# Six more pairs of one block in plain fp32, small tables loaded in pieces, biases added in their own block

## The chip, the cores and the metric

The kernel runs on the eight cores of one Trainium2 chip, each with its own 512 of the 4096 nodes. The cores do not exchange data. The time is device microseconds (us) of the slowest core; lower is better. The engines of a core are PE (TensorE, matrix products), DVE (VectorE), ACT (ScalarE), POOL (GpSimd) and SP (SyncE, which here issues loads), and 16 DMA engines move data from the chip's memory.

## What is computed

The reference is two graph layers on a dense 4096 x 4096 matrix `adj`, cut here to what matters:

```python
h = relu(layernorm(x))
x = x + (1/(sum(adj, 1) + beta))[:, None] * (adj @ h + beta[:, None]*h) @ kernel + bias   # layer 1
h = relu(layernorm(x))                                   # layer 2 reads all rows of layer 1
messages = h @ W_msg + b_msg
gates = sigmoid((messages@W_q) @ (messages@W_k).T / scale + gate_bias) * adj * adj
updated = relu(concat([h, gates @ messages]) @ W_upd + b_upd)
return x + layernorm(updated)*ln_gamma + ln_beta
```

Layer 2 of a core's 512 rows needs the messages of all 4096 nodes, so each core computes layer 1 for all nodes and layer 2 for its own 512.

## The kernel before

**Blocks, units, chunks.** Layer 1 runs in 8 blocks of 512 nodes. For one block the whole of a 4096 x 512 slice of `adj` streams in: 8 tiles of 1 MB, each of 4 chunks of 128 neighbours. Two chunks are a *unit* `(b, k)`, `k` from 0 to 15, so a tile holds units 2q and 2q+1. Tiles are numbered through here as d0 to d7 for block 0, d8 to d15 for block 1, d16 on for block 2. Tile d lies in slot d mod 5 of the ring `adj`.

**Two ways to do a unit.** A *plain* unit (called native in the code) multiplies the fp32 tile `adj` by the fp32 copy of h in `msg`: one product for each chunk, line L396, which the trace shows as two PE instructions each. A *split* unit first has ACT copy the tile into `tile_hi` (rounded to fp32r, L619) and POOL or DVE compute `tile_lo` = `adj` - `tile_hi` (L1008 on POOL, L830 on DVE); PE then does three fp32r products for each chunk (L379, L380, L383), of which the third needs `tile_lo`. `NATIVE` says which units are plain: all of block 0, and units 14 and 15 of the others. `LO_ON_VECTOR` (block 1) and `LO_ON_VECTOR_GATED` (blocks 2 to 7) say whose `tile_lo` DVE makes; POOL makes the rest. There are five buffers of `tile_hi` and `tile_lo`.

**Order.** Every engine runs a program written out by hand: a loop over blocks and units, in which each engine has numbers for the `k` at which it does a step of the epilogue of the block before. These are, for block 0 inside block 1: PE's projection (L428, L430) at k=1; DVE's sum of degrees (`finish_degrees`, L824) at k=1 and `residual` with its layer statistics at k=5; POOL's `normaliser` at k=7; ACT's `relu` at k=11; PE's transpose at k=9, message product at k=11 (L442) and `own_update` at k=12 (L454). ACT's copies of the messages (L667, L668) have place 16, which is k=0 of block 2, behind `tile_hi` of unit 0 of block 2 and ahead of its copy of the degrees of block 1 (L634) and of `tile_hi` of unit 1. DVE also adds every unit of `adj` into `deg_ps` (L816 for the first two, L819 for the others).

**Loads.** SP issues everything on one queue. A tile's load waits until the tile five before it is done with: by PE for a plain unit, by the engine that makes `tile_lo` for a split one, and by DVE's degrees for both (`tile_done`). Between the tiles stand the eight loads of `x`, the table `rows` (bias of layer 1, `b_upd`, gamma, beta, gate bias, spread over all partitions, 256.5 KB) behind d6, and the six weight matrices (384 KB) behind d7. PE's first projection waits for the weights. POOL adds the bias of layer 1 to `x1` (`add_bias`), for the first three blocks before its first `tile_lo`, and for block b+1 at k=3 of block b after that.

Of the kernel before, what the change touches and what calls it, by code (L numbers as in the profile page):

```python
# [20 lines left out]
P = 128  # L21
N = 4096
F = 128
W = N // CORES
BLOCKS = N // W
# [4 lines left out]
UNITS = CHUNKS // PAIR  # L30
# [3 lines left out]

NATIVE = {b: range(UNITS) if b == 0 else (14, 15) for b in range(BLOCKS)}

LO_ON_VECTOR_GATED = (3, 7, 11)
LO_ON_VECTOR = (2, 5, 8, 11)  # L40


GROUPS = QUADS
# [1 line left out]
GROUP_SIZE = [QUAD] * GROUPS  # L45

X_AFTER_QUAD = {0: (1, 2), 1: (3,), 2: (4,), 3: (5,), 4: (6,), 5: (7,)}
ROWS_AFTER_QUAD = 6
WEIGHTS_AFTER_QUAD = 7


GATED_FROM = 2
# [7 lines left out]

X_STATS_AT = {1: 3, 3: 4, 5: 5, 7: 6, 9: 7}

PE_G, ACT_G_HI, DVE_G_LO = 3, 7, 11
WARM_UP = 16


# [2 lines left out]
(ACT_SUMS, ACT_DEG, ACT_RELU, ACT_TURNED, ACT_MSG, ACT_MSG_OUT, ACT_OWN, ACT_Q_HI) = 3, 0, 11, 14, 16, 18, 19, 21  # L69
(DVE_DEG, DVE_RESIDUAL, DVE_MSGT_LO, DVE_Q_LO) = 1, 5, 17, 20  # L70
POOL_RSTD = 7
POOL_BIAS, POOL_BIAS_EARLY = 3, 3
DVE_OWN = 15
ACT_DIAGONAL = 8

# [9 lines left out]
def native(b, k):  # L85
    return k in NATIVE.get(b, ())

# [6 lines left out]
def gated(b):  # L94

    return b - GATED_FROM if GATED_FROM <= b < GATED_FROM + IN_STREAM else None
# [10 lines left out]
NATIVES = [(b, k) for b in range(BLOCKS) for k in range(UNITS) if native(b, k)]  # L107
LO_VECTOR = [(b, k) for b, k in SPLIT if k in (LO_ON_VECTOR if gated(b) is None else LO_ON_VECTOR_GATED)]
LO_POOL = [u for u in SPLIT if u not in LO_VECTOR]
# [3 lines left out]
def gnn_kernel(nc, x, adj_t, weights, rows, cols, out):  # L113
    ctx = ExitStack()
    with ctx:
        def sb(name, shape, dt=F32):
            return ctx.enter_context(nc.sbuf_tensor(name, shape, dt))
# [4 lines left out]
        def sem(name):  # L122
            return ctx.enter_context(nc.semaphore(name))
# [20 lines left out]
        w_sb = sb("w_sb", [P, 6, F])  # L144
        W0, WMSG, WU_H, WU_A, WQ_T, WK_T = (w_sb[:, k, :] for k in range(6))
        rows_sb = sb("rows_sb", [P, 4 * F + 1])
        BIAS0, B_UPD, GAMMA, BETA_LN = (rows_sb[:, k * F:(k + 1) * F] for k in range(4))
# [30 lines left out]


        x_landed = [sem(f"x_landed{g}") for g in range(GROUPS)]  # L180
        w_landed = sem("w_landed")
        rows_landed = sem("rows_landed")
        cols_landed = sem("cols_landed")
# [142 lines left out]
        def group_cols(ap, g):  # L326
            return ap[:, GROUP_START[g]:GROUP_START[g] + GROUP_SIZE[g], :]
# [9 lines left out]
        @block.sync  # L337
        def _(sp):
            def tile_done(d):

                b, q = d // QUADS, d % QUADS
                for k in (2 * q, 2 * q + 1):
                    if native(b, k):
                        sp.wait_ge(native_used, NATIVES.index((b, k)) + 1)
                    else:
                        wait_lo(sp, (b, k))
                sp.wait_ge(deg_added, b * DEG_OPS + 2 * q + 1)

            def load(d, b, q):
                if d >= RING:  # L350
                    tile_done(d - RING)
                sp.dma_start(adj[:, d % RING, :, :], adj_t[b, q]).then_inc(adj_landed[d % RING], 16)

            def load_x(g):
                sp.dma_start(group_cols(x1, g), group_cols(x, g)).then_inc(x_landed[g], 16)

            load_x(0)
            for d in range(BLOCKS * QUADS):
                load(d, d // QUADS, d % QUADS)
                for g in X_AFTER_QUAD.get(d, ()):  # L360
                    load_x(g)
                if d == ROWS_AFTER_QUAD:
                    sp.dma_start(rows_sb[:, :], rows.partition_broadcast(P)).then_inc(rows_landed, 16)
                if d == WEIGHTS_AFTER_QUAD:
                    sp.dma_start(w_sb[:, :, :], weights).then_inc(w_landed, 16)
            for x_tail in range(IN_STREAM, BLOCKS):
                load(BLOCKS * QUADS + x_tail - IN_STREAM, 0, x_tail)
            for half in range(2):
                sp.wait_ge(out_ready, half + 1)
                sp.dma_start(half_cols(out, half), half_nodes(node_a, 0, half).rearrange("p a f -> p (a f)")).then_inc(  # L370
                    out_stored, 16)
            sp.wait_ge(out_stored, 32)
# [3 lines left out]
        def _(pe):  # L376
# [41 lines left out]
            def project(e):  # L418

                spare = agg_ps[:, e % 2, :]  # L420
                pe.wait_ge(sums_copied, e + 1)
                pe.wait_ge(deg_done, e + 1)
                if e == 0:
                    pe.wait_ge(w_landed, 16)
                else:
                    pe.wait_ge(msgt_split, e)
                for a in range(QUAD):
                    pe.matmul(spare[:, a:a + 1], sub(deg_sb, a), ones[:, 0:1], start=True, stop=True)  # L428
                for a in range(QUAD):
                    mm = pe.matmul(sub(scr, a), sub(agg_sb, a), W0, start=True, stop=True)  # L430
                mm.then_inc(projected, 1)
# [114 lines left out]
            for b in range(BLOCKS):  # L546
                for k in range(UNITS):
                    if k == 0:
                        add_diagonal(b)
                    neighbour_sums(b, k)  # L550
                    if b == 1 and k == PE_G:
                        pe.matmul(logit_ps[:, 0, 0:F], WQ_T, WK_T, start=True, stop=True).then_inc(g_ready, 1)
                    for e, place in epilogues(b, k):
                        epilogue(e, place)
                    for pair in gate_stage(b, k, PE_LOGITS):
                        logits(*pair)
                    for pair in gate_stage(b, k, AGGREGATE):
                        aggregate(*pair)
# [229 lines left out]
        def _(dve):  # L788
# [73 lines left out]
            def own_terms():  # L862

                dve.wait_ge(own_copied, 1)
                dve.tensor_tensor(u1[:, :, :], u1[:, :, :], B_UPD.unsqueeze(1).broadcast_to([P, QUAD, F]),
                                  ALU.add).then_inc(u1_ready, 1)
                dve.wait_ge(h2_ready, 1)
                dve.tensor_tensor(nodes(x1, 0), nodes(x1, 0), BETA_LN.unsqueeze(1).broadcast_to([P, QUAD, F]),
                                  ALU.add).then_inc(beta_added, 1)
# [26 lines left out]
            for b in range(BLOCKS):  # L896
                for k in range(UNITS):
                    if (b, k) in LO_VECTOR:
                        part_lo(b, k)
                    if b and k == DVE_DEG:  # L900
                        finish_degrees(b - 1)
                    add_degrees(b, k)
                    if b == 0 and k in X_STATS_AT:
                        x_stats(X_STATS_AT[k])
                    if b == 1 and k == DVE_G_LO:
                        dve.wait_ge(g_hi_ready, 1)
                        dve.tensor_tensor(g_lo[:, :], logit_ps[:, 0, 0:F], g_hi[:, :].bitcast(F32),
                                          ALU.subtract).then_inc(g_lo_ready, 1)
                        dve.wait_ge(rows_landed, 16)
                    for e, place in epilogues(b, k):  # L910
                        epilogue(e, place)
                    if b == BLOCKS - 1 and k == DVE_OWN:
                        own_terms()
                    for pair in gate_stage(b, k, DVE_GATE):
                        gates(*pair)
# [56 lines left out]
        def _(pool):  # L972
# [20 lines left out]
            def h_part_lo(g):  # L993
                pool.wait_ge(h_hi_ready, g + 1)
                pool.tensor_tensor(group_cols(h_lo, g), group_cols(msg, g), group_cols(h_hi, g).bitcast(F32),
                                   ALU.subtract).then_inc(h_lo_ready, 1)

            def add_bias(g):
                pool.wait_ge(h_ready, g + 1)
                here = group_cols(x1, g)  # L1000
                pool.tensor_tensor(here, here, BIAS0.unsqueeze(1).broadcast_to([P, GROUP_SIZE[g], F]),
                                   ALU.add).then_inc(bias_added, 1)
# [8 lines left out]
            for g in range(GROUPS):  # L1011
                normaliser(g, ln_group(g))
                if g >= 3:
                    h_part_lo(g - 3)
            pool.wait_ge(rows_landed, 16)
            for g in range(POOL_BIAS_EARLY):
                h_part_lo(GROUPS - 3 + g)
                add_bias(g)
            for b in range(BLOCKS):
                for k in range(UNITS):  # L1020
                    if (b, k) in LO_POOL:
                        adj_lo(b, k)
                    if k == POOL_BIAS and POOL_BIAS_EARLY <= b + 1 < GROUPS:
                        add_bias(b + 1)
                    if b > 0 and k == POOL_RSTD:
                        normaliser(LN_FIRST + b - 1, LN_BLOCK)
            for half in range(2):
# [45 lines left out]
```

## Time and profile before

| | |
|---|---|
| median of 3 runs | 323.75 us (321.9 to 323.89) |
| the profiled execution | 323.59 us, of which the slowest core's span is 321.8 us |
| spans of the eight cores | 314.6 to 321.8 us, core 2 the slowest |
| busy share of core 2's span | PE 91%, DVE 80%, POOL 80%, ACT 62% |
| bytes moved by core 2 | 78.79 MB, mean 245 GB/s |

All rows below are of core 2 in that execution, in microseconds from the start of its span. The time of the execution is 1.8 us more than the span. The busy shares are means over the whole span; which engine is waited for differs from block to block, so the rows are taken by block.

### The profile page before, as it was taken

Reading aid. Unit: us, or ns where it says so; the run is one execution under the profiler, and the core shown is the slowest. Engines: PE = TensorE matmul, PEld = TensorE weight load, DVE = VectorE, ACT = ScalarE, POOL = GpSimd, SP = SyncE. Lnnn points to the kernel's source line nnn. Section 1 sums busy time; section 2 is a strip of 40 time slices with the busy share of each in tenths; the row PEclk is TensorE's granted clock in tenths of the full one; section 3 lists DMA queues with packets and bytes.
Section 4 is the critical chain, followed back from the end, with each engine's and each line's share of the span. In section 5 each row is a group of like instructions: output and inputs, shape, how many; then the busy total and the mean of one; then the engine's idle time right before and its main releaser. Section 6 shows DMA issues by size and latency. Waiting matters only on the chain.

```text
span 321.8 us, 3764 instructions; the slowest of 8 cores (314.6 to 321.8 us)
## 1 busy us (share of the span) xinstructions
PE 293.2 (91%) x1197; PEld 207.6 (65%) x1197; DVE 257.1 (80%) x375; ACT 200.3 (62%) x294; POOL 256.3 (80%) x170
## 2 busy tenths in 40 slices
PE   7697854999997799999998999999998999999991
PEld 7342332887686566886686758875786668866651
DVE  1497836999999988798968987998799886994734
ACT  4364708185849784796539764886579746874631
POOL 2475677999899999997999979997999989970302
PEclk9999997599999999999999799999999999999997
DMA  6999999947599863999299935998599929950000
GB/s 167 281 374 253 261 330 337 285 164 275 231 235 386 323 232 125 295 354 380 56 252 363 384 145 169 335 357 319 148 299 336 348 84 314 325 235 0 3 2 33
DMA packets 13125, 78.79 MB, mean 245 GB/s; under 512 B 1584, under 2 KB 1840, under 8 KB 4656
## 3 DMA queue, kind: packets, MB, share of 16 engines
q1 hardware_dynamic: 11232, 72.23, 66.7%
q10 hardware_dynamic: 1872, 6.31, 7.0%
q8 instruction: 10, 0.16, 0.2%
q14 instruction: 11, 0.09, 0.1%
HBM read 78.27 MB, written 0.26 MB: 244 GB/s over the span
## 4 chain that ended last, share of the span: by engine, by line
PE 42%; DVE 17%; POOL 16%; DMA 15%; issue 4%; ACT 4%; SPq 1%; POOLq 0%; DVEq 0%; ACTq 0%
POOL tile_lo L1008 12%; DMA adj<-in_adj_t 10%; DVE deg_ps L819 10%; PE gate_agg_ps L487 8%; PE agg_ps L383 6%; PE agg_ps L379 6%; PE agg_ps L380 6%; PE agg_ps L396 5%; DMA x<-in_x 5%; DVE tile_lo L830 3%; ACT tile_hi L619 2%; PE scr L442 1%; PE logit_ps L379 1%; PE logit_ps L383 1%; PE logit_ps L380 1%
## 5 line engine op out<-in xcount | busy, mean ns | idle before, releaser
L1008 POOL TENSOR_TENSOR tile_lo<-adj,tile_hi 128x1024 fp32r<-128x1024 f32 x76 | 198.0, 2635 | 16.3 <-ACT tile_hi L619 16.1
L819 DVE TENSOR_TENSOR deg_ps<-deg_ps,adj 128x1024 f32<-128x1024 f32 x112 | 137.3, 1226 | 8.4 <-DMA adj<-in_adj_t 3.6
L619 ACT ACTIVATE tile_hi<-adj 128x1024 fp32r<-128x1024 f32 x98 | 101.4, 1053 | 47.0 <-PE agg_ps L383 27.9
L383 PE MATMUL agg_ps<-tile_lo,h_hi 128*128 128x512 f32 x196 | 79.3, 405 | 7.6 <-POOL tile_lo L1008 7.6
L379 PE MATMUL agg_ps<-tile_hi,h_hi 128*128 128x512 f32 x196 | 83.0, 423 | 3.2 <-ACT tile_hi L619 3.2
L380 PE MATMUL agg_ps<-tile_hi,h_lo 128*128 128x512 f32 x196 | 78.1, 398 | 0.0
L396 PE MATMUL agg_ps<-adj,msg 128*128 128x512 f32 x120 | 55.0, 597 | 7.3 <-DMA adj<-in_adj_t 7.2
L383 PEld LDWEIGHTS agg_ps<-tile_lo,h_hi 128*128 128x128 f32 x196 | 37.8, 193 | 19.8 <-POOL tile_lo L1008 12.0
L830 DVE TENSOR_TENSOR tile_lo<-adj,tile_hi 128x1024 fp32r<-128x1024 f32 x22 | 46.6, 2118 | 2.1 <-ACT tile_hi L619 2.0
L379 PEld LDWEIGHTS agg_ps<-tile_hi,h_hi 128*128 128x128 f32 x196 | 38.0, 194 | 11.9 <-issue 5.2
L380 PEld LDWEIGHTS agg_ps<-tile_hi,h_lo 128*128 128x128 f32 x196 | 37.9, 193 | 9.2 <-issue 1.9
L396 PEld LDWEIGHTS agg_ps<-adj,msg 128*128 128x128 f32 x120 | 21.8, 190 | 34.0 <-issue 21.7
L981 POOL TENSOR_SCALAR ve_sb<-mean_var_sb 128x4 f32<-128x4 f32 (+1 forms) x11 | 5.3, 482 | 26.8 <-DVE mean_var_sb L799 26.2
L605 ACT ACTIVATE msg<-x,agg_sb 128x128 f32<-128x128 f32 x32 | 13.2, 482 | 16.5 <-POOL agg_sb L991 16.5
L487 PE MATMUL gate_agg_ps<-gate_adj,msg 128*128 128x512 f32 x48 | 22.6, 592 | 0.0
L694 ACT ACTIVATE logit_ps<-logit_ps,rows_sb 128x1024 f32<-128x1024 f32 x14 | 15.0, 1074 | 5.6 <-PE logit_ps L383 5.5
L795 DVE BATCH_NORM_STATS2 agg_sb<-x 128x6 f32<-128x128 f32 x32 | 7.0, 280 | 12.9 <-DMA x<-in_x 12.8
L487 PEld LDWEIGHTS gate_agg_ps<-gate_adj,msg 128*128 128x128 f32 x48 | 9.1, 190 | 11.1 <-issue 11.0
L835 DVE TENSOR_TENSOR inv_deg<-agg_ps,cols_sb 128x4 f32<-128x4 f32 x8 | 1.3, 158 | 16.7 <-PE scr L430 12.4
L881 DVE TENSOR_TENSOR gate_adj<-gate_adj,logit_ps 128x1024 f32<-128x1024 f32 x12 | 14.5, 1210 | 0.0
L981 POOL TENSOR_SCALAR agg_sb<-agg_sb 128x4 f32<-128x4 f32 x8 | 2.8, 345 | 14.7 <-DVE agg_sb L799 14.7
L824 DVE TENSOR_TENSOR deg_sb<-deg_ps,deg_sb 128x512 f32<-128x512 f32 x8 | 5.5, 690 | 9.5 <-ACT deg_sb L634 9.5
(114 smaller groups left out, 360.1 us busy)
## 6 DMA issues: line engine op xcount, KB each, us to landing
adj<-in_adj_t SPq DMA_DIRECT2D x66, 1024.0 KB, 10.6
gate_adj<-in_adj_t ACTq DMA_DIRECT2D x12, 512.0 KB, 10.9
x<-in_x SPq DMA_DIRECT2D x8, 256.0 KB, 13.7
w_sb<-in_weights SPq DMA_DIRECT2D x1, 384.0 KB, 20.4
rows_sb<-in_rows SPq DMA_DIRECT2D x1, 256.5 KB, 18.5
out<-node_a SPq DMA_DIRECT2D x2, 128.0 KB, 1.7
cols_sb<-in_cols ACTq DMA_DIRECT2D x1, 16.5 KB, 3.4
```

The source lines that it names most:

```text
L379: pe.matmul(dst, w_hi, m_hi, start=start, stop=False)
L380: pe.matmul(dst, w_lo, m_hi, start=False, stop=False)
L383: return pe.matmul(dst, w_hi, m_lo, start=False, stop=stop)
L396: mm = pe.matmul(dst, msg[:, c, :], adj_unit(b, k)[:, i, :], start=start, stop=stop)
L487: mm = pe.matmul(gate_agg_ps[:, :], msg[:, c, :], gate_pair(x, pr)[:, i, :], start=c == 0, stop=c == CHUNKS - 1)
L605: i = act.activation(msg[:, c, :], x1[:, c, :], ACT.Relu, bias=shift[:, n:n + 1], scale=rstd[:, n:n + 1])
L619: act.activation(tile_hi[:, tile_slot(unit), :, :], adj_unit(b, k), ACT.Copy).then_inc(hi_ready, 1)
L694: act.activation(logits_of(m)[:, :, :], logits_of(m)[:, :, :], ACT.Sigmoid, bias=GATE_BIAS, scale=float(F) ** -0.5).then_inc(sig_ready, 1)
L819: dve.tensor_tensor(deg_ps[:, :, :], deg_ps[:, :, :], here, ALU.add).then_inc(deg_added, 1)
L830: dve.tensor_tensor(tile_lo[:, s, :, :], adj_unit(b, k), tile_hi[:, s, :, :].bitcast(F32), ALU.subtract).then_inc(lo_vector_ready, 1)
L881: dve.tensor_tensor(gate_pair(x, pr), gate_pair(x, pr), logits_of(m)[:, :, :], ALU.mult).then_inc(gate_ready, 1)
L1008: pool.tensor_tensor(tile_lo[:, s, :, :], adj_unit(b, k), tile_hi[:, s, :, :].bitcast(F32), ALU.subtract).then_inc(lo_pool_ready, 1)
```

## The change

Block 1 gets six more plain units (0, 1, 2, 3, 6 and 9), so that eight of its sixteen are plain. DVE makes `tile_lo` of units 5 and 10 there, in place of 2, 5, 8 and 11. The table `rows` and the weights are loaded in two pieces each: the bias of layer 1 and the first weight matrix (64 KB each) behind d7, the other five matrices (320 KB) behind d9, the rest of `rows` (192.5 KB) behind d14. POOL adds the bias of block b at k=3 of block b. The product of two weight matrices that is done once (`PE_G`) moves from k=3 to k=7 of block 1, and its two followers with it.

```diff
-NATIVE = {b: range(UNITS) if b == 0 else (14, 15) for b in range(BLOCKS)}
+NATIVE = {b: (14, 15) for b in range(BLOCKS)}
+NATIVE[0] = tuple(range(UNITS))
+NATIVE[1] = (0, 1, 2, 3, 6, 9, 14, 15)
...
-LO_ON_VECTOR = (2, 5, 8, 11)
+LO_ON_VECTOR = (5, 10)
...
-ROWS_AFTER_QUAD = 6
-WEIGHTS_AFTER_QUAD = 7
+FIRST_WEIGHT_AFTER_QUAD = 7
+WEIGHTS_AFTER_QUAD = 9
+ROWS_AFTER_QUAD = 14
...
-PE_G, ACT_G_HI, DVE_G_LO = 3, 7, 11
+PE_G, ACT_G_HI, DVE_G_LO = 7, 10, 12
...
-POOL_BIAS, POOL_BIAS_EARLY = 3, 3
+POOL_BIAS = 3
...
+                if d == FIRST_WEIGHT_AFTER_QUAD:
+                    sp.dma_start(BIAS0, rows[0:F].partition_broadcast(P)).then_inc(bias_landed, 16)
+                    sp.dma_start(W0, weights[:, 0, :]).then_inc(w0_landed, 16)
+                if d == WEIGHTS_AFTER_QUAD:
+                    sp.dma_start(w_sb[:, 1:6, :], weights[:, 1:6, :]).then_inc(w_landed, 16)
                 if d == ROWS_AFTER_QUAD:
-                    sp.dma_start(rows_sb[:, :], rows.partition_broadcast(P)).then_inc(rows_landed, 16)
-                if d == WEIGHTS_AFTER_QUAD:
-                    sp.dma_start(w_sb[:, :, :], weights).then_inc(w_landed, 16)
+                    sp.dma_start(rows_sb[:, F:4 * F + 1], rows[F:4 * F + 1].partition_broadcast(P)).then_inc(
+                        rows_landed, 16)
...
                 if e == 0:
-                    pe.wait_ge(w_landed, 16)
+                    pe.wait_ge(w0_landed, 16)
...
                     if b == 1 and k == PE_G:
+                        pe.wait_ge(w_landed, 16)
...
                 dve.wait_ge(own_copied, 1)
+                dve.wait_ge(rows_landed, 16)
...
-                        dve.wait_ge(rows_landed, 16)
...
-            pool.wait_ge(rows_landed, 16)
-            for g in range(POOL_BIAS_EARLY):
-                h_part_lo(GROUPS - 3 + g)
-                add_bias(g)
+            for g in range(GROUPS - 3, GROUPS):
+                h_part_lo(g)
+            pool.wait_ge(bias_landed, 16)
...
-                    if k == POOL_BIAS and POOL_BIAS_EARLY <= b + 1 < GROUPS:
-                        add_bias(b + 1)
+                    if k == POOL_BIAS:
+                        add_bias(b)
```

Three places in the order of instructions (line numbers of the changed kernel are a few higher than those before). First SP's queue of loads; before, from d5 on:

```order
L352 DMA adj<-in_adj_t 128x2048
L355 DMA x<-in_x 128x512
L352 DMA adj<-in_adj_t 128x2048
L363 DMA rows_sb<-in_rows 128x513
L352 DMA adj<-in_adj_t 128x2048
L365 DMA w_sb<-in_weights 128x768
L352 DMA adj<-in_adj_t 128x2048 x58
```

and after, from d6 on:

```order
L357 DMA adj<-in_adj_t 128x2048 x2
L368 DMA rows_sb<-in_rows 128x128
L369 DMA w_sb<-in_weights 128x128
L357 DMA adj<-in_adj_t 128x2048 x2
L371 DMA w_sb<-in_weights 128x640
L357 DMA adj<-in_adj_t 128x2048 x5
L373 DMA rows_sb<-in_rows 128x385
```

Ahead of d8 (the tile behind the weights before, the first of the `x2` in the middle after) 640.5 KB of tables have become 128 KB, and 320 KB stand between d9 and d10.

Second PE at the turn from block 0 to block 1 (`diagonal` is the term beta times h that opens a block, `ones,deg_sb` and `w_sb,agg_sb` are the projection of block 0); before:

```order
L396 MATMUL agg_ps<-adj,msg 128x512 x32
L414 MATMUL agg_ps<-diagonal,msg 128x128 x4
L379 MATMUL agg_ps<-tile_hi,h_hi 128x512
L380 MATMUL agg_ps<-tile_hi,h_lo 128x512
L383 MATMUL agg_ps<-tile_lo,h_hi 128x512
```

and after:

```order
L405 MATMUL agg_ps<-adj,msg 128x512 x32
L423 MATMUL agg_ps<-diagonal,msg 128x128 x4
L405 MATMUL agg_ps<-adj,msg 128x512 x4
L437 MATMUL agg_ps<-ones,deg_sb 128x1 x4
L439 MATMUL scr<-w_sb,agg_sb 128x128 x4
L405 MATMUL agg_ps<-adj,msg 128x512 x4
L388 MATMUL agg_ps<-tile_hi,h_hi 128x512
```

Units 0 to 3 need nothing but their tile now; the first product that needs ACT and POOL is that of unit 4.

Third DVE in block 1, from `finish_degrees` of block 0 to that of block 1; before:

```order
L824 TENSOR_TENSOR deg_sb<-deg_ps,deg_sb 128x512
L816 TENSOR_TENSOR deg_ps<-adj 128x1024
L830 TENSOR_TENSOR tile_lo<-adj,tile_hi 128x1024
L819 TENSOR_TENSOR deg_ps<-deg_ps,adj 128x1024 x3
L830 TENSOR_TENSOR tile_lo<-adj,tile_hi 128x1024
L819 TENSOR_TENSOR deg_ps<-deg_ps,adj 128x1024
L835 TENSOR_TENSOR inv_deg<-agg_ps,cols_sb 128x4
```

and after:

```order
L834 TENSOR_TENSOR deg_sb<-deg_ps,deg_sb 128x512
L826 TENSOR_TENSOR deg_ps<-adj 128x1024
L829 TENSOR_TENSOR deg_ps<-deg_ps,adj 128x1024 x3
L840 TENSOR_TENSOR tile_lo<-adj,tile_hi 128x1024
L829 TENSOR_TENSOR deg_ps<-deg_ps,adj 128x1024
L845 TENSOR_TENSOR inv_deg<-agg_ps,cols_sb 128x4
```

One of the two `tile_lo` ahead of the residual (`inv_deg` is its first step) has gone, and behind it one of two likewise.

## Rows read from the trace of the kernel before

**Rows 1.** Windows of core 2: length, busy time by engine, granted clock, DMA share, GB/s.

```profile
core 2: us, PE busy (x) PEld busy (x) DVE busy (x) ACT busy (x) POOL busy (x), PEclk, DMA share, GB/s
...
46.20:51.50 5.30, 1.76 (x11) 1.16 (x9) 0.69 (x1) 2.29 (x3) 1.26 (x2) 1.00 0.98 331
51.50:65.20 13.70, 12.05 (x36) 9.70 (x37) 13.41 (x13) 6.62 (x8) 13.49 (x5) 0.50 0.93 299
65.20:86.20 21.00, 20.95 (x93) 15.57 (x92) 19.82 (x26) 15.40 (x25) 19.51 (x11) 1.00 0.66 248
86.20:124.60 38.40, 34.83 (x152) 25.33 (x151) 35.74 (x40) 27.83 (x38) 37.62 (x19) 1.00 0.72 246
124.60:157.70 33.10, 33.10 (x148) 24.82 (x147) 29.23 (x37) 22.17 (x30) 30.03 (x16) 1.00 0.84 286
```

**Rows 2.** Chain that ended last, pieces from 82.9 on: start, length, what.

```profile
82.94 1.06 ACT tile_hi L619
...
84.06 6.60 POOL tile_lo L1008 x2
90.66 1.23 POOL x L1001
...
109.77 0.50 PE agg_ps L383
...
152.66 1.72 PE agg_ps L396 x4
```

**Rows 3.** Waits of PE in block 2: total, times, longest.

```profile
PE agg_ps L383 <- POOL tile_lo L1008: 3.6, 3, 1.7
```

**Rows 4.** Timeline of ACT in block 1: start, length, instruction [idle before it].

```profile
49.21 1.06 ACT L619 ACTIVATE tile_hi<-adj 128x1024 fp32r<-128x1024 f32 x1 [8.79 <-DMA adj<-in_adj_t]
...
54.34 2.00 ACT L619 ACTIVATE tile_hi<-adj 128x1024 fp32r<-128x1024 f32 x2 [0.26 <-DMA adj<-in_adj_t]
...
75.68 1.06 ACT L619 ACTIVATE tile_hi<-adj 128x1024 fp32r<-128x1024 f32 x1
80.92 0.69 ACT L667 ACTIVATE node_b<-scr,cols_sb 128x512 f32<-128x512 f32 x1 [4.18 <-PE logit_ps L454]
...
82.44 0.60 ACT L634 ACTIVATE deg_sb<-deg_ps 128x512 f32<-128x512 f32 x1 [0.25 <-DVE deg_ps L819]
```

**Rows 5.** DVE from 50.7 to 83.0 by line: count, busy, mean ns, idle.

```profile
L819 DVE TENSOR_TENSOR deg_ps<-deg_ps,adj 128x1024 f32<-128x1024 f32 x14 | 17.2, 1227 | 0.5
L830 DVE TENSOR_TENSOR tile_lo<-adj,tile_hi 128x1024 fp32r<-128x1024 f32 x4 | 8.8, 2200 | 0.0
```

**Rows 6.** Timeline of DVE: start of the residual of block 0, and what follows it.

```profile
63.81 0.15 DVE L835 TENSOR_TENSOR inv_deg<-agg_ps,cols_sb 128x4 f32<-128x4 f32 x1
...
66.57 2.47 DVE L819 TENSOR_TENSOR deg_ps<-deg_ps,adj 128x1024 f32<-128x1024 f32 x2
```

**Rows 7.** POOL from 50 to 84 by line, its `tile_lo`: count, busy, mean ns.

```profile
L1008 POOL TENSOR_TENSOR tile_lo<-adj,tile_hi 128x1024 fp32r<-128x1024 f32 x11 | 29.9, 2745 | 4.4 <-ACT tile_hi L619 4.4
```

**Rows 8.** Timeline of POOL: first step of the normaliser, and what follows it.

```profile
67.86 0.23 POOL L981 TENSOR_SCALAR ve_sb<-mean_var_sb 128x4 f32<-128x4 f32 x1
...
70.18 12.79 POOL L1008 TENSOR_TENSOR tile_lo<-adj,tile_hi 128x1024 fp32r<-128x1024 f32 x5
```

**Rows 9.** Timeline of PE: start, length (a matmul's end overlaps the next).

```profile
53.36 0.63 PE L379 MATMUL agg_ps<-tile_hi,h_hi 128*128 128x512 f32 x1
...
54.64 0.63 PE L379 MATMUL agg_ps<-tile_hi,h_hi 128*128 128x512 f32 x1
...
70.23 0.39 PE L379 MATMUL agg_ps<-tile_hi,h_hi 128*128 128x512 f32 x1
...
71.59 0.39 PE L379 MATMUL agg_ps<-tile_hi,h_hi 128*128 128x512 f32 x1
...
90.51 0.95 PE L428 MATMUL agg_ps<-ones,deg_sb 128*128 128x1 f32 x8
91.32 1.14 PE L430 MATMUL scr<-w_sb,agg_sb 128*128 128x128 f32 x8
92.21 0.48 PE L379 MATMUL agg_ps<-tile_hi,h_hi 128*128 128x512 f32 x1
```

**Rows 10.** DMA issues of the page: KB each, median us to landing.

```profile
cols_sb<-in_cols ACTq DMA_DIRECT2D x1, 16.5 KB, 3.4
```

More of the change, by code:

```diff
@@ L180, in gnn_kernel @@
         x_landed = [sem(f"x_landed{g}") for g in range(GROUPS)]
+        w0_landed = sem("w0_landed")
+        bias_landed = sem("bias_landed")
         w_landed = sem("w_landed")
```

## The prediction

> **What bounds the kernel now.** I read the windows first, cut where PE opens a block: at 46.2, 86.2 and 124.6 us [rows 1]. Block 1 takes 40.0 us, block 2 38.4 and block 3 33.1. In block 3 PE is busy 33.1 of 33.1 us: it is the bound, and what happens to it there is a matter of products alone. Block 1 is another thing. Up to 65.2 the DMA engines are full (share 0.98, then 0.93), after that at 0.66. PE works 1.76 of the first 5.3 us, then the granted clock falls to 0.50, that is 1.2 GHz, for 13.7 us, in which PE is busy 12.05 us at half speed; DVE and POOL are busy 13.4 and 13.5 us of these.
>
> The chain that ended last tells what of block 1 reaches the end [rows 2]: not PE's last product, but ACT's `tile_hi` of unit 1 of block 2 at 82.94, behind which POOL works from 84.06 without a stop until PE takes the product that starts at 109.77. PE waits for POOL 3.6 us in block 2 [rows 3], so PE could enter block 2 up to 3.6 us later at no cost. The quantity to follow is therefore the time at which POOL starts `tile_lo` of unit 1 of block 2, **T = 84.06**: as T moves, the end of the kernel moves, as long as later blocks repeat themselves.
>
> Who sets T? In ACT's timeline [rows 4] `tile_hi` of that unit stands behind the message copies, which began at 80.92 after 4.18 us of waiting for PE's `own_update` (L454), and behind the copy of the degrees, which waited at 82.44 for DVE. So two paths end there together: PE as far as unit 12, and DVE's degrees of all 16 units. DVE had 0.5 us of idle time on its way: 17.2 us of degrees, 8.8 us of `tile_lo`, the rest small [rows 5]. It could begin only when ACT had copied the degrees of block 0, and ACT stood 8.79 us at `tile_hi` of unit 0, whose tile d8 landed at 49.2 [rows 4].
>
> **Prices.** A split unit takes PE 1.36 us at full clock (70.23 to 71.59), and three of its six products 1.28 at half clock (53.36 to 54.64), so 2.56 [rows 9]. A plain unit takes 1.72 [rows 2]. Six units made plain cost PE 6 x 0.36 = 2.2 us. POOL's `tile_lo` is 2.75 us on average [rows 7], and four go; DVE's is 2.20 [rows 5], and two go; six copies of 1.06 go from ACT [rows 4]. The projection takes 1.70 (90.51 to 92.21) [rows 9], the residual with its statistics 2.76 (63.81 to 66.57) [rows 6], the normaliser 2.32 (67.86 to 70.18) [rows 8].
>
> **The load queue.** Ahead of d8 640.5 KB of tables become 128 KB: 525 thousand bytes less, at 331 GB/s [rows 1] 1.6 us, and I take d8 at 47.5 instead of 49.2. The bounds are 0 (512-byte pieces as slow as the pieces of 2 and 3 KB they replace) and 2.0 us (all 656 thousand bytes gone). d10 had landed at 54.34 [rows 4]; with 1.7 off and 320 KB (1.0 us) put ahead of it, 53.7. Later tiles land no later than before: their loads are released sooner, and of the queue's share a third was free after 65.2 [rows 1].
>
> The Trainium skill, "DMA: Bandwidth & Descriptors", section "Rules for kernel authors", speaks against this part: it wants many small transfers put together into a large one, since under 64 KB mostly overhead is paid, and the change makes four transfers of two, two of them of 64 KB. By that rule the 1.7 us would not be gained and more might be lost, and the sum would be that of the queue's rival below; by the row on bytes it stays as it is.
>
> **The walk through block 1 (core 2, full clock).** With d8 at 47.5 PE does units 0 and 1 by 50.9 and the projection by 52.6; what that waits for (DVE's degrees, ACT's copy of the sums) is ready, since ACT no longer stands at `tile_hi` of unit 0. Units 2 and 3 end at 56.1. Unit 4 needs d10 (53.7), ACT (54.8) and POOL (57.5); PE then has 0.9 left, 58.4. Unit 5 ends at 59.8, the plain unit 6 at 61.5, unit 7 at 62.8. For unit 8 POOL must first do the normaliser, which stands behind unit 7 in its program and needs DVE's statistics. DVE: degrees of unit 4 until 54.9; `tile_lo` of unit 5 from 55.9 (ACT's second copy) to 58.1; degrees of unit 5, 59.3; residual, 62.1. POOL: normaliser 64.4, `tile_lo` of unit 8 67.1. **PE waits there 3.8 us**, a new wait. From the start of unit 8 to ACT's message copies it took 9.33 us before (71.59 to 80.92) [rows 4, 9]; now 0.45 of it is done early and unit 9 costs 0.36 more: 67.1 + 9.2 = 76.3. DVE has from 62.1 ten degrees (12.3), one `tile_lo` (2.2) and 0.3 left: 76.9. ACT: message copies and degrees 76.3 to 78.1 (as from 80.92 to 82.94), `tile_hi` 79.1. Before, it ended at 84.0: **T moves by 4.9 us**. PE enters block 2 4.7 us earlier, so it lags T by 0.2 us, inside its 3.6 us of slack.
>
> **What costs nothing, and its cover.** PE's new wait for five weight matrices at k=7 (62.8) queues all of PE behind it; the load stands ahead of d10, which landed 9 us sooner. DVE's wait for the rest of `rows` moves to block 7. Three biases leave POOL's way before its first `tile_lo`, but POOL was idle there until ACT's copy (4.4 us) [rows 7]. Block 7 gets one more bias, 1.23 us [rows 2]; blocks 3 to 6 carry one each, and block 3 is PE's own 33.1 us; without that cover it would cost 1.2. The moved weight product has its followers at k=10 and 12, well before block 2 wants it. d16 must have landed when ACT reaches the messages at 76.3; at the latest that is before 75.68, where ACT copied from it in this trace [rows 4].
>
> **Sum.** 323.6 (profiled execution: span 321.8 and 1.8 around it) - 4.9 = **318.7 us**. The profiled execution lies 0.16 below the median, so both give the same forecast.
>
> **Rivals.**
> - *POOL does not wait for DVE.* If the statistics come in time, POOL's own work is the floor: from 54.8 seven `tile_lo` and the normaliser, 21.5 us, T = 76.3, 7.8 us earlier: 315.8; with POOL's `tile_lo` at the 2.56 us of its later five (12.79 for five) [rows 8] 314.6. For it: PE's sum alone would reach the messages at 71.3. Against it: DVE stood without idle time in the same stretch.
> - *The queue gives nothing.* d8 at 49.2, d10 at 55.3: DVE's statistics 1.5 us later, unit 8 at 68.7, T moves by 3.3: 320.3. If instead one small transfer ahead of d10 holds it for the 3.4 us that the small load of `cols` needed [rows 10], T moves by 1.5: 322.1. For it: all these loads stand in one queue with full engines. Against it: the bytes do get fewer.
> - *The clock still falls.* If PE runs its plain units at half clock for the same 13.7 us from 47.5 on, it is 6.85 us behind; 0.95 of that is taken up at unit 4 and 3.8 at unit 8, so T moves by 2.8: 320.8. Against it: in the trace PE had worked 1.76 of 5.3 us when the clock fell [rows 1]; now it has 3.4 us of product for each tile.
> - *Slower.* The same mechanism, held longer. A plain unit at half clock is 3.4 us, above the 2.56 of the split unit it replaces. From 19 us at half clock on, PE's delay (half of it, less 4.75) eats the 4.9; from 26 us on the kernel is over 1% slower; 30 us would give 328.9. For it: over 13.7 us PE was busy 12.05 and the clock stayed down [rows 1]. Against it: it did rise then, and it would have to stay down twice as long.
> - *Block 2 takes it back.* T moves, but tiles d17 to d20 do not, since DMA is full from 47.5 on: about 323. Against it: the share of 0.66 after 65.2.
>
> **How the numbers follow.** Forecast 0.50 (317.0 to 320.0), POOL's floor 0.15, the queue 0.15, the clock 0.12, block 2 0.04, slower 0.04. A measurement of this kernel can tell about 1% from no change, here 320.5 and below or 327 and above. Faster by over 1%: the first two, half of the queue's and a quarter of the clock's cases, 0.75. Slower by over 1%: 0.04. The rest, 0.21, is within 1%. The range is from POOL's floor with short `tile_lo` (314.0) to the queue's worse case with a little of the clock (322.5).
>
> **What would show it.** In the changed profile: d8 landing at 47 to 48; PE starting unit 0 of block 1 on a tile's landing and not on ACT; no window of clock 0.50 between 47 and 65 or a short one; one wait of PE for POOL of 3 to 4 us near 63, with POOL waiting for DVE's statistics just before; DVE's degrees of block 1 done by 77; ACT's message copies near 76 and T near 79; block 2 still some 38 us. I am wrong if DVE's residual comes much earlier or later than 59 to 62, if the clock is down for long, or if PE in block 2 waits for tiles instead of for POOL.

## The result, and the profile after

| | before | after |
|---|---|---|
| median of 4 runs | 323.82 us (321.9 to 324.47) | 318.82 us (317.97 to 341.52) |
| ratio, 95% interval | | 0.9872 [0.9825, 0.9919] |
| profiled execution; slowest span | 323.59; 321.8 us (core 2) | 318.75; 316.9 us (core 6) |
| span of core 2 | 321.8 us | 316.3 us |
| spans of the eight cores | 314.6 to 321.8 us | 311.5 to 316.9 us |
| T on core 2 | 84.06 us | 78.94 us |
| T, mean of the eight cores | 82.0 us | 78.3 us |

The changed kernel is 1.3% faster. The run of 341.52 us was disturbed on four cores and is left out of the ratio. T is the start of POOL's `tile_lo` of unit 1 of block 2, as in the prediction; "T on all cores" below is read from each core's own timelines in the same way. All rows are of core 2.

The windows (columns as in [rows 1]), now with bounds at the turns of the story:

```profile
core 2: us, PE busy (x) PEld busy (x) DVE busy (x) ACT busy (x) POOL busy (x), PEclk, DMA share, GB/s
44.40:52.50 8.10, 8.06 (x31) 4.71 (x32) 3.70 (x3) 0.00 (x0) 0.00 (x0) 1.00 0.97 322
52.50:62.50 10.00, 7.94 (x29) 4.61 (x27) 8.95 (x19) 6.68 (x11) 6.10 (x5) 1.00 1.00 310
62.50:65.10 2.60, 0.00 (x0) 0.00 (x0) 2.46 (x3) 2.60 (x6) 2.52 (x3) 1.00 1.00 254
65.10:68.50 3.40, 3.19 (x6) 2.16 (x7) 3.40 (x2) 1.62 (x2) 3.40 (x3) 0.50 0.95 341
68.50:81.40 12.90, 12.85 (x53) 8.38 (x52) 10.92 (x12) 6.91 (x10) 9.57 (x4) 1.00 0.76 261
81.40:119.40 38.00, 34.77 (x151) 25.23 (x149) 34.76 (x40) 27.49 (x37) 37.19 (x19) 1.00 0.74 249
```

The 13.7 us at a granted clock of 0.50 [rows 1] are gone from the opening of the block: PE is busy 8.06 of the first 8.1 us, at full clock. In their place stand 2.6 us in which PE does nothing, and behind these 3.4 us at 0.50 (1.2 GHz). Block 2 is 38.0 us long, 38.4 before.

The chain that ended last, its pieces in block 1 (start, length, what):

```profile
36.10 16.45 DMA adj<-in_adj_t
52.57 2.02 ACT tile_hi L629 x2
54.60 2.54 DVE tile_lo L840
57.15 1.14 DVE deg_ps L829
...
58.60 1.14 DVE x L858 x4
...
61.67 1.01 POOL ve_sb L995
...
62.95 2.31 POOL tile_lo L1018
...
67.38 2.34 PE agg_ps L405 x4
...
78.94 6.61 POOL tile_lo L1018 x2
85.55 1.23 POOL x L1011
```

This is the walk of the prediction read backwards: T at 78.94, behind it PE's products, POOL's `tile_lo` of unit 8, the normaliser, DVE's residual and statistics, DVE's `tile_lo` of unit 5, ACT's copies, and the landing of tile **d10** at 52.5. Before, the same chain entered at d8 and went through ACT's copies to DVE:

```profile
27.24 21.95 DMA adj<-in_adj_t
...
49.21 1.06 ACT tile_hi L619
50.26 0.50 ACT deg_sb L634
...
50.78 0.70 DVE deg_sb L824
```

PE's timeline at its waits (start, length, instruction, [idle before it]); it answers to [rows 9]:

```profile
44.44 3.70 PE L405 MATMUL agg_ps<-adj,msg 128*128 128x512 f32 x8 [0.65 <-DMA adj<-in_adj_t]
...
56.12 0.50 PE L392 MATMUL agg_ps<-tile_lo,h_hi 128*128 128x512 f32 x1 [1.64 <-POOL tile_lo L1018]
...
65.31 0.79 PE L392 MATMUL agg_ps<-tile_lo,h_hi 128*128 128x512 f32 x1 [2.82 <-POOL tile_lo L1018]
```

ACT, to be read beside [rows 4]:

```profile
52.57 2.01 ACT L629 ACTIVATE tile_hi<-adj 128x1024 fp32r<-128x1024 f32 x2 [9.03 <-DMA adj<-in_adj_t]
...
76.16 0.69 ACT L677 ACTIVATE node_b<-scr,cols_sb 128x512 f32<-128x512 f32 x1 [4.04 <-PE logit_ps L463]
76.75 0.68 ACT L678 ACTIVATE msgt_hi<-scr,cols_sb 128x512 fp32r<-128x512 f32 x1
77.32 0.60 ACT L644 ACTIVATE deg_sb<-deg_ps 128x512 f32<-128x512 f32 x1
```

The copy of the degrees has no idle time before it any more, so on this core PE's path and not DVE's set T. POOL, beside [rows 8]:

```profile
61.13 0.23 POOL L991 TENSOR_SCALAR ve_sb<-mean_var_sb 128x4 f32<-128x4 f32 x1 [1.73 <-DVE mean_var_sb L809]
...
62.90 12.71 POOL L1018 TENSOR_TENSOR tile_lo<-adj,tile_hi 128x1024 fp32r<-128x1024 f32 x5
78.94 6.61 POOL L1018 TENSOR_TENSOR tile_lo<-adj,tile_hi 128x1024 fp32r<-128x1024 f32 x2 [3.33 <-ACT tile_hi L629]
```

POOL stands 1.73 us for DVE's statistics just ahead of the normaliser, and unit 8 pays for that. The waits of PE in block 2, to be set beside [rows 3], are 3.2 us where they were 3.6:

```profile
PE agg_ps L392 <- POOL tile_lo L1018: 3.2, 3, 1.3
```

DVE from 44 to 79 us by line (beside [rows 5]); the degrees cost what they cost, two `tile_lo` are left of four, and they are longer, 2.63 us for 2.20:

```profile
L829 DVE TENSOR_TENSOR deg_ps<-deg_ps,adj 128x1024 f32<-128x1024 f32 x14 | 17.2, 1228 | 4.9 <-DMA adj<-in_adj_t 4.4
L840 DVE TENSOR_TENSOR tile_lo<-adj,tile_hi 128x1024 fp32r<-128x1024 f32 x2 | 5.3, 2631 | 0.8 <-ACT tile_hi L629 0.8
```

### The profile page after: what moved, and what is told of

It is laid out like the page before. It is cut to its first block, busy times and chain, and to the rows that moved or that the text cites. A ratio compares the mean times of both kernels' runs of the same rounds, so it can differ in the third digit from the quotient of the medians.

```text
span 316.9 us, 3725 instructions; the slowest of 8 cores (311.5 to 316.9 us)
## 1 busy us (share of the span) xinstructions
PE 290.2 (92%) x1185; PEld 200.6 (63%) x1185; DVE 249.8 (79%) x373; ACT 194.6 (61%) x288; POOL 243.1 (77%) x166
## 4 chain that ended last, share of the span: by engine, by line
PE 50%; DMA 17%; POOL 17%; DVE 7%; ACT 3%; SPq 2%; issue 2%; POOLq 0%; DVEq 0%; ACTq 0%
POOL tile_lo L1018 13%; DMA adj<-in_adj_t 10%; PE agg_ps L392 8%; PE gate_agg_ps L496 8%; PE agg_ps L388 7%; PE agg_ps L389 7%; DMA x<-in_x 7%; PE agg_ps L405 6%; DVE deg_ps L829 3%; ACT tile_hi L629 2%; DVE tile_lo L840 2%; PE scr L451 2%; PE logit_ps L388 2%; PE logit_ps L392 1%; PE logit_ps L389 1%
## 5 line engine op out<-in xcount | busy, mean ns | idle before, releaser
L1018 POOL TENSOR_TENSOR tile_lo<-adj,tile_hi 128x1024 fp32r<-128x1024 f32 x72 | 186.4, 2618 | 23.5 <-ACT tile_hi L629 23.3
L629 ACT ACTIVATE tile_hi<-adj 128x1024 fp32r<-128x1024 f32 x92 | 95.5, 1054 | 43.4 <-DMA adj<-in_adj_t 22.9
L392 PE MATMUL agg_ps<-tile_lo,h_hi 128*128 128x512 f32 x184 | 73.4, 399 | 8.9 <-POOL tile_lo L1018 8.9
L388 PE MATMUL agg_ps<-tile_hi,h_hi 128*128 128x512 f32 x184 | 77.1, 419 | 0.7 <-ACT tile_hi L629 0.7
L405 PE MATMUL agg_ps<-adj,msg 128*128 128x512 f32 x144 | 67.7, 613 | 5.2 <-DMA adj<-in_adj_t 5.2
L389 PE MATMUL agg_ps<-tile_hi,h_lo 128*128 128x512 f32 x184 | 72.0, 391 | 0.0
L405 PEld LDWEIGHTS agg_ps<-adj,msg 128*128 128x128 f32 x144 | 27.4, 197 | 36.6 <-issue 28.3
L840 DVE TENSOR_TENSOR tile_lo<-adj,tile_hi 128x1024 fp32r<-128x1024 f32 x20 | 40.1, 2005 | 2.2 <-ACT tile_hi L629 2.1
L388 PEld LDWEIGHTS agg_ps<-tile_hi,h_hi 128*128 128x128 f32 x184 | 34.8, 189 | 9.6 <-issue 3.7
L389 PEld LDWEIGHTS agg_ps<-tile_hi,h_lo 128*128 128x128 f32 x184 | 34.8, 189 | 8.7 <-issue 2.2
L991 POOL TENSOR_SCALAR ve_sb<-mean_var_sb 128x4 f32<-128x4 f32 (+1 forms) x11 | 6.3, 569 | 28.4 <-DVE mean_var_sb L809 27.9
L496 PE MATMUL gate_agg_ps<-gate_adj,msg 128*128 128x512 f32 x48 | 22.6, 592 | 0.0
L805 DVE BATCH_NORM_STATS2 agg_sb<-x 128x6 f32<-128x128 f32 x32 | 7.0, 281 | 13.7 <-DMA x<-in_x 13.7
L654 ACT ACTIVATE agg_sb<-agg_ps 128x512 f32<-128x512 f32 x7 | 4.2, 600 | 14.6 <-PE agg_ps L405 14.6
## 6 DMA issues: line engine op xcount, KB each, us to landing
rows_sb<-in_rows SPq DMA_DIRECT2D x1, 192.5 KB, 12.5
```

Of the source, the lines that this page charges most:

```text
L388: pe.matmul(dst, w_hi, m_hi, start=start, stop=False)
L389: pe.matmul(dst, w_lo, m_hi, start=False, stop=False)
L392: return pe.matmul(dst, w_hi, m_lo, start=False, stop=stop)
L405: mm = pe.matmul(dst, msg[:, c, :], adj_unit(b, k)[:, i, :], start=start, stop=stop)
L496: mm = pe.matmul(gate_agg_ps[:, :], msg[:, c, :], gate_pair(x, pr)[:, i, :], start=c == 0, stop=c == CHUNKS - 1)
L629: act.activation(tile_hi[:, tile_slot(unit), :, :], adj_unit(b, k), ACT.Copy).then_inc(hi_ready, 1)
```

## The experiments

Theory: block 1 was bound by the chain from d8 through ACT, DVE and POOL to T, and four plain units at its head take d8 out of it; what is left hangs on d10 and on the statistics. Rivals: the half clock of block 1 was the cost; the loads were the cost; the end of the kernel does not follow T.

**1. The clock alone.** The kernel before, with twelve small products of PE (on the identity, nothing reads them) at the head of block 1:

```diff
+                    if b == 1 and k == 0:
+                        for _ in range(FILL):
+                            pe.matmul(scr[:, 0:P], ident[:, :], ident[:, :], start=True, stop=True)
```

> The kernel before, with 12 more small products of PE ahead of block 1 to keep its clock up. T is the start of POOL's work on unit 1 of block 2; in the kernel before it lies 34.8 to 34.9 us behind the landing of d8 on all eight cores, though their time at half clock between 38 and 100 us is 3.4 to 13.7 us (mean 9.0), and the mean T is 82.0. Theory (DVE's chain from d8 sets T): even if the time at half clock gets shorter, T stays 34.9 behind d8, mean 82 give or take 0.5, and the time stays within 1% of the kernel before. Rival (the change gained by keeping the clock up): T comes 3 us earlier or more, and the time falls to about 320.

Measured: 321.26 us beside 321.85 for the kernel before, ratio 0.999 [0.9968, 1.0011]. Its windows, with two of the bounds of [rows 1]:

```profile
46.20:51.50 5.30, 5.30 (x40) 4.72 (x39) 2.92 (x2) 3.27 (x4) 3.56 (x2) 1.00 0.98 332
51.50:65.20 13.70, 12.05 (x48) 9.98 (x47) 13.12 (x21) 8.16 (x14) 13.62 (x6) 0.75 0.99 344
```

Over the eight cores the time at half clock between 38 and 100 us fell from 9.0 us (profile before) to 2.1, and the distance from d8's landing to T stayed at 34.9 us on the mean. (T is 81.0 us, 1.0 earlier than in the profile before, because d8 landed 1.0 us earlier in this execution.) In the kernel before it is 34.8 to 34.9 us on every core, with 3.4 us at half clock on one and 13.7 on another. The clock cost nothing there, and this rival falls.

**2. The two parts apart.** First the plain units, with the loads, the waits on them and the biases' table as before:

```diff
-FIRST_WEIGHT_AFTER_QUAD = 7
-WEIGHTS_AFTER_QUAD = 9
-ROWS_AFTER_QUAD = 14
+WEIGHTS_AFTER_QUAD = 7
+ROWS_AFTER_QUAD = 6
```

> The change without the moved loads: rows behind d6 and weights behind d7 whole, as before; plain units and biases as in the change. Theory (the plain units move the start of DVE's and POOL's chain from d8 to d10): T lies 25.4 to 26.6 us behind the landing of d10, which lands as before (mean 53.3), so T is 79 and the slowest core gains 3 us: about 320.5. Rival (the load queue did it): T stays at 82 and the time at 323.8.

Measured, on the chip of experiment 1: 318.72 us, ratio 0.9908 [0.9878, 0.9938]; T is 77.9 us on the mean (81.0 in experiment 1), and T - d10 is 26.2 us, as expected. Of these 3.1 us 0.7 lies already in the landing of d10 (51.7 us, 52.4 in experiment 1), whose load was the same: executions of one load order can differ by that much. Then the loads and the biases as changed, with the units split as before:

```diff
-NATIVE[1] = (0, 1, 2, 3, 6, 9, 14, 15)
+NATIVE[1] = (14, 15)
...
-LO_ON_VECTOR = (5, 10)
+LO_ON_VECTOR = (2, 5, 8, 11)
...
-PE_G, ACT_G_HI, DVE_G_LO = 7, 10, 12
+PE_G, ACT_G_HI, DVE_G_LO = 3, 7, 11
```

> The change without its plain units: units 0, 1, 2, 3, 6 and 9 of block 1 split as before, with the loads and biases of the change. Theory (T lies 34.9 us behind d8 while unit 0 is split): d8 lands near 44.4 instead of 47.2 (means), T is 79.3, the slowest core gains 2 to 3 us: about 321. With the run above the two parts then gain about 3 each and together 3.7, not 6, since with plain units it is no more d8 but d10 that counts. Rival (the plain units are the whole gain): T stays 82 and the time 323.8.

Measured, same chip: 321.46 us, ratio 0.9988 [0.9963, 1.0013]: no gain that can be told. d8 does land 2.2 us earlier than in experiment 1 (43.9 and 46.1 on the mean), but T only 1.0 us: d8 to T is 36.1 us, 1.2 more, so T (80.0 on the mean) lies between the two lines of expectation. POOL's timeline shows where it begins:

```profile
45.82 8.98 POOL L1018 TENSOR_TENSOR tile_lo<-adj,tile_hi 128x1024 fp32r<-128x1024 f32 x3 [2.94 <-ACT tile_hi L629]
54.77 1.27 POOL L1011 TENSOR_TENSOR x<-x,rows_sb 128x512 f32<-128x512 f32 x1
55.99 8.12 POOL L1018 TENSOR_TENSOR tile_lo<-adj,tile_hi 128x1024 fp32r<-128x1024 f32 x3
```

The bias at k=3 now stands between `tile_lo`s that follow each other without a gap. It reaches T through DVE, whose chain from d8 sets T here. DVE's `tile_lo` of unit 5, in experiment 1 and here:

```profile
58.35 1.99 DVE L834 TENSOR_TENSOR tile_lo<-adj,tile_hi 128x1024 fp32r<-128x1024 f32 x1
```

```profile
56.22 3.25 DVE L840 TENSOR_TENSOR tile_lo<-adj,tile_hi 128x1024 fp32r<-128x1024 f32 x1
```

It begins 11.6 us behind d8's landing on all eight cores of both runs, and ends 1.08 to 1.09 us behind the POOL `tile_lo` that was under way when it began. In experiment 1 that one had begun 1.5 us before, here, pushed back by the bias, only 0.2 us before. So DVE takes 3.24 to 3.27 us instead of 1.98 to 2.04, and that is the 1.2. With four plain units at the head of the block the two biases stand ahead of POOL's first `tile_lo`, where it is idle, which is the cover that the prediction named, in another place.

The price of the loads was still open, so the whole change was run again, on another chip:

> The changed kernel again, on one chip with the next three. Theory (the plain units are the gain, the moved loads add nothing that can be measured): a ratio to the kernel before of 0.985 to 0.992, as the plain units alone had (0.991), T 25.4 to 27.8 us behind the landing of d10. Rival (the loads add 1 us on top): a ratio near 0.985 or below it.

Measured: 317.81 us beside 322.16, ratio 0.9863 [0.9828, 0.9897], which both lines of expectation allow. And on a third, plain units alone and whole change together:

> The plain units alone, with the loads and the biases as before, beside the whole change on the same chip, to price the moved loads. Theory: the moved loads buy at most 0.3% once eight units are plain, because the walk starts at d10 and the moved loads bring d10 at most 0.5 us earlier; so this kernel stands at 0.988 to 0.991 of the kernel before and within 0.3% of the whole change. Rival (the 1.7 us that the prediction gave to the queue): this kernel is 0.5% or more slower than the whole change, about 0.992 against 0.987.

> The whole change, beside the plain units alone. Theory: ratio to the kernel before of 0.985 to 0.989, within 0.3% of the kernel with the plain units alone. Rival: 0.5% or more faster than that kernel. In the trace T - d10 is 25.4 to 27 us in both.

Measured beside 321.52 us: plain units alone 319.31 us, 0.992 [0.9892, 0.9947]; whole change 317.80 us, 0.988 [0.9848, 0.9912]. The intervals overlap. But the traces agree with the medians: with the moved loads d10 lands 1.1 us earlier on the mean (51.3 and 52.4; the theory allowed 0.5 at most), T comes 0.8 us earlier (77.8 and 78.6), and the mean span is 1.0 us shorter (313.0 and 314.0). Against it, experiment 2 has the plain units alone with d10 at 51.7 and T at 77.9, on another chip. So the loads seem worth about 1 us of the 4 to 5, the plain units the rest; both lines of expectation, 0.3% at most or 0.5% at least, stand at the edges of what was measured, and it is not settled between them.

The Trainium skill ("DMA: Bandwidth & Descriptors", "Rules for kernel authors") wants small transfers put together, since under 64 KB mostly overhead is paid. No piece here is under 64 KB; for pieces of 64 KB and more the landings of d8 and d10 show no such loss. DMA issues of the whole change, last run, core 0 (KB each, median us to landing):

```profile
w_sb<-in_weights SPq DMA_DIRECT2D x1, 320.0 KB, 16.5
...
rows_sb<-in_rows SPq DMA_DIRECT2D x1, 192.5 KB, 12.6
rows_sb<-in_rows SPq DMA_DIRECT2D x1, 64.0 KB, 14.6
w_sb<-in_weights SPq DMA_DIRECT2D x1, 64.0 KB, 14.2
```

With the plain units alone the tables of 384 and 256.5 KB took 19.7 and 19.4 us on that core, and d8 and d10 landed later, not earlier (47.3 and 53.6 us there, 43.6 and 51.6 with the pieces). The moved loads do have a price further back: with `rows` behind d14, d16 lands 1.2 us later on the mean (71.0 us, 69.8 with the plain units alone). In the change T lies 5.5 us or more behind d16, but in experiment 3 T follows that landing; no run tries another place for `rows`.

**3. The statistics.** DVE's residual of block 0 at k=3 instead of 5, POOL's normaliser at k=4 instead of 7:

```diff
-                if k == DVE_RESIDUAL:
+                if k == (3 if e == 0 else DVE_RESIDUAL):
...
-                    if b > 0 and k == POOL_RSTD:
+                    if b > 0 and k == (4 if b == 1 else POOL_RSTD):
```

> The changed kernel with DVE's residual and statistics of block 0 at k=3 instead of 5 and POOL's normaliser at k=4 instead of 7, in block 1 alone. Theory (DVE's chain behind d10 sets T, and PE's wait at unit 8 is POOL's wait for these statistics): the 2.8 us wait of PE goes, DVE's chain behind d10 is 2.6 us shorter, T comes 2.5 to 3.5 us earlier (mean 75 to 76), and the time is 315 to 316.5. Rival (the landings of d12 to d16 set T): PE's wait shrinks but T moves by less than 1 us, 318 to 319.

Measured, chip of experiment 1: 316.08 us, ratio 0.9818 [0.9775, 0.9862], as the theory had it. PE's waits in block 1:

```profile
PE agg_ps L392 <- POOL tile_lo L1018: 1.6, 3, 0.8
PE agg_ps L456 <- ACT msgt_hi L678: 0.9, 1, 0.9
```

The wait at unit 8 is gone, the half clock behind it too (0.4 us on the mean of the cores, from 3.0 in the first profile of the change), and T is 75.5 us on the mean. The wait that comes instead is for ACT:

```profile
70.56 1.06 ACT L629 ACTIVATE tile_hi<-adj 128x1024 fp32r<-128x1024 f32 x1 [5.02 <-DMA adj<-in_adj_t]
71.53 0.67 ACT L677 ACTIVATE node_b<-scr,cols_sb 128x512 f32<-128x512 f32 x1
```

ACT copies unit 0 of block 2 first and so stands 5.02 us for the landing of d16; on all eight cores the message copies begin 1.0 us after that landing. With ACT's order as it is, the queue of the loads has become the bound of block 1.

**4. Which plain units count.** The change with units 6 and 9 split again (`NATIVE[1] = (0, 1, 2, 3, 14, 15)`):

> The changed kernel with units 6 and 9 of block 1 split again; POOL makes their tile_lo, so that of the six plain units only the first four are left. Theory: POOL's chain behind d10 gets two tile_lo longer, one of which fits into its wait for DVE's statistics: T 26.5 to 28.5 us behind d10, 1 to 2 us later than in the changed kernel, 0.3 to 0.6% slower than that. Rival (the gain is the number of plain units): a third of the gain goes, 1.5 us and T 1.3 us later; if PE is the bound, it is faster by 0.7 us.

Measured, chip of the second run of the change: 317.98 us, 0.9859 [0.9829, 0.989], beside 317.81 for the whole change. My expectation of a slower kernel missed: T - d10 is 26.9 us on the mean, 26.5 in the change, and units 6 and 9 buy nothing that can be told. Of the six plain units it is the first four that count.

**5. Does block 2 answer to POOL?** The change with one more plain unit in block 2 (`NATIVE[2] = (9, 14, 15)`):

> The changed kernel with unit 9 of block 2 plain as well. From T to the opening of block 3 it took 40.4 to 40.5 us on average in all runs so far, with 3.2 to 3.6 us of PE's waits for POOL. Theory (POOL's chain from T on sets the end of block 2): one tile_lo less takes 2 to 2.6 us off that stretch, 38 to 38.5, and PE's waits in block 2 fall below 1.5 us; the time falls by 2 to 2.5 us against the changed kernel. Rival (later blocks give it back, or PE is the bound): the stretch shrinks by less than 1 us or the time stays.

Measured, same chip: 316.10 us, 0.9806 [0.9771, 0.9841]. PE's waits in block 2, against three for POOL of 3.3 us in the change itself:

```profile
PE agg_ps L393 <- POOL tile_lo L1019: 1.3, 1, 1.3
PE logit_ps L389 <- DVE gate_adj L893: 1.0, 1, 1.0
```

One `tile_lo` of POOL less shortens the way from T to block 3 by 0.85 us (40.45 to 39.6), not by the 2 or more that I expected: DVE's gate is late next. The medians differ by 1.7 us; this trace shows only half of that. Both together, experiment 3 and this one:

> The early residual and normaliser of block 1 and the plain unit 9 of block 2 together. Theory: both act on the one chain one behind the other, so they add: T 3 us and the stretch behind it 2 us shorter than in the changed kernel, a ratio to the kernel before near 0.973 to 0.977, some 313 to 314 us. Rival (one bound hides the other): no better than the early residual alone, ratio 0.982.

Measured: 314.84 us, **0.9761 [0.973, 0.9792]**: the gains add, and this version beats both kernels.

**6. The landing of d16.** The last version again, and with ACT's message copies ahead of its copy of unit 0 of block 2, whose `tile_lo` goes to DVE:

```diff
-                if k == ACT_MSG:
+                if k == (ACT_MSG if e else 15):
...
-LO_VECTOR = [(b, k) for b, k in SPLIT if k in (LO_ON_VECTOR if gated(b) is None else LO_ON_VECTOR_GATED)]
+LO_VECTOR = [(b, k) for b, k in SPLIT
+             if k in (LO_ON_VECTOR if gated(b) is None else LO_ON_VECTOR_GATED) or (b, k) == (2, 0)]
```

> The early residual and normaliser together with a plain unit 9 of block 2, as before, as the base for the next kernel: 0.974 to 0.978 of the kernel before, T = landing of d16 + 3.75 us on every core.

> The last kernel, with ACT's two message copies of block 0 ahead of its copy of unit 0 of block 2, and the low part of that unit made by DVE instead of POOL. Theory (the landing of d16 sets T, through ACT's copy of unit 0 of 1.06 us, the message copies behind it and POOL's 2.5 us of work on that unit): T is then d16 + 2.1 to 2.8 us, about 1.1 us earlier, PE no longer waits for ACT's message copies, and the kernel is 0.2 to 0.4% faster than its base, 0.971 to 0.974 of the kernel before. Rival: block 2 takes it back, because DVE has 1.6 to 2.2 us more of work in it: the time from T to block 3 grows from 39.7 to 40.5 or more and the time stays within 0.1% of the base.

Measured, chip of the third run of the change: base 314.90 us, 0.9781 [0.9751, 0.9811], with T 3.74 to 3.80 us behind the landing of d16 on all eight cores, as expected; messages first 315.40 us, 0.9809 [0.9782, 0.9835]. No gain, and T did not move (75.1 and 75.6 us on the mean), so both theory and rival missed. ACT:

```profile
70.47 0.69 ACT L679 ACTIVATE node_b<-scr,cols_sb 128x512 f32<-128x512 f32 x1 [5.12 <-PE logit_ps L465]
71.06 0.68 ACT L680 ACTIVATE msgt_hi<-scr,cols_sb 128x512 fp32r<-128x512 f32 x1
71.63 1.06 ACT L631 ACTIVATE tile_hi<-adj 128x1024 fp32r<-128x1024 f32 x1
```

The copies now wait for PE's `own_update` and begin at 70.47, 0.4 us after d16 landed on this core (70.1). On cores 1, 6 and 7 they begin 2.1 to 4.0 us after it, and on seven of the eight cores T is 24.1 to 24.3 us behind d10: it is PE's path from d10, and no longer the landing, that sets T. And the copy of unit 0, which the base did ahead of the message copies, now stands behind the message copies, so that from these to T it takes 3.72 us instead of 2.76. In the base DMA is full through block 1 (from 50.1 us, where d10 lands, to 76.2, where PE enters block 2):

```profile
50.10:76.20 26.10, 24.07 (x91) 14.99 (x90) 22.56 (x30) 17.71 (x27) 22.04 (x12) 1.00 1.00 325
```

## Why the prediction was right

Its quantity was the right one. In the kernel before, in the change and in experiments 1 to 4 block 3 opens 40.4 to 40.6 us after T on the mean of the cores, so what T gains arrives there; core 2's span fell 5.5 us while its T fell 5.1. Its steps, on core 2:

| step | predicted | measured |
|---|---|---|
| d8 lands | 47.5 | 44.4 |
| d10 lands | 53.7 | 52.5 |
| `tile_lo` of unit 4 done | 57.5 | 56.1 |
| statistics done | 62.1 | 61.0 |
| normaliser done | 64.4 | 62.9 |
| PE's wait at unit 8 | 3.8 | 2.82 |
| PE goes on at unit 8 | 67.1 | 65.3 |
| from there to the message copies | 9.2 | 10.85 |
| message copies | 76.3 | 76.2 |
| DVE's degrees done | 76.9 | 76.4 |
| T | 79.1 | 78.9 |
| block 2 | 38 | 38.0 |

**Right:** the new wait at unit 8 and its cause (POOL behind the normaliser behind DVE's statistics), PE starting block 1 on a landing, the waits left in block 2, and that block 2 did not take the gain back.

**Mis-sized, and cancelling:** on core 2 the term of the load queue was too small. d8 came 4.8 us earlier there, past the bound of 2.0. On the mean of the eight cores, between kernels on one chip, it is 2.2 (experiments 1 and 3), 1.6 (the two halves of experiment 2, 45.5 and 43.9) and 2.6 us (46.2 and 43.6 in the last pair). So the 1.6 us from bytes alone stand at the lower edge, and the rest on core 2 is a difference between executions: with the loads as before its d8 landed at 49.2, 46.8, 44.7 and 47.1 us in four of them. It mattered little, since behind four plain units only d10 counts, and that came 1.2 us earlier than predicted. Everything down to unit 8 was then 1 to 2 us early. The charge for DVE's `tile_lo` was too low: it took 2.54 and 2.72 us, and 2.20 was charged.

**Missed:** "later tiles land no later" did not hold for d15, which landed at 69.1 us on the mean, 67.7 before; nothing in block 1 waited for it. And the forecast had no half clock after the new wait; it was there, 3.4 us of it, as a small dose of the rival on the clock. It cost 1.7 us of PE's time (half of 3.4), which accounts for the 1.65 us that the way to the message copies was too long. The cores show its price: over three profiled executions of the change T - d10 is 25.5 us on the six cores without half clock behind that wait (DVE's degrees come last there), 26.3 to 26.6 on the fifteen with 3.4 us of it, and 27.8 to 27.9 on the three with 6.8. So the 4.9 us forecast for core 2 and the 5.1 measured agree because two errors of opposite sign met; on the mean of the eight cores T moved by 3.7. That the forecast time was met to 0.1 us is luck too: the slowest core is now core 6, whose T is 80.5.

**Rivals.** POOL's floor put T 22.6 us behind d10 (76.3 and 53.7). With the statistics out of the way (experiment 3) T - d10 is 23.3 to 25.7 us on the eight cores: the landing of d16 decides before that floor does. (The range names 314.0 us for this floor with short `tile_lo`; the sum in the rival itself gives 314.6.) "The queue gives nothing" fell on the landings; but the loads without the plain units give nothing in time (experiment 2), which the prediction did not weigh: its bias at k=3 has no cover there.

## What to carry to other kernels

Follow one instruction whose start the end of the kernel follows, and walk back from it: what the head of a block gains is worth only what the next landing, the next small serial step (here the layer statistics) and the next queue position let through. A wait that a walk predicts should be charged twice, once for itself and once for a clock that may be low behind it, as it was on 18 of the 24 cores of the three profiled executions of the change. When a wait moves to a new place, the next thing to try is to move what it waits for: two numbers of order took PE's new wait away and some 0.5% more time with it.

## What was not expected of the hardware

The granted clock stood at 0.50 for 13.7 us [rows 1] with no effect on the end, since other engines were later there; it fell for 3.4 us behind 2.82 us in which PE did nothing, and there some 1.0 us of it reached T. The chain at the place, not the level, tells the cost. Small tables in the load queue held the large tiles behind them for as long as their bytes or longer: 525 thousand bytes fewer at 331 GB/s are 1.6 us, and d8 came 1.6 to 2.6 us earlier.

DVE and POOL do not compute `tile_lo` independently. On all eight cores DVE's instruction takes 1.2 to 1.3 us or, whenever it takes longer, ends 1.08 to 1.09 us behind the POOL `tile_lo` that was under way when it began: 137 of 176 instructions before, 130 of 160 after. Its price is thus a matter of when POOL's last one began, and no mean of a profile (2.20, then 2.63 us) carries over to another order.
